# One attention head in four weighted by a power on GpSimd, values by pairs of heads, tail by halves: a transformer block on eight cores

## The chip, the cores and the metric

One Trainium2 chip, 8 cores. Each core computes two of the 16 sequences from input to output, alone, with all weights; nothing passes between cores. The metric is the device time in microseconds of the slowest core. The engines are TensorE (PE; its weight loads are shown as PEld), VectorE (DVE), ScalarE (ACT), GpSimd (POOL) and SyncE (SP), which issues the transfers.

## The reference

For each sequence of 512 tokens of 256 numbers, four residual steps:

```python
x = x + mamba_and_moe(layernorm(x))      # state-space scan over 512 inner channels, 16 states; then 8 experts, 2 of them kept per token
x = x + ffn(layernorm(x))                # 768 hidden, silu(gate) * up
x = x + attention(layernorm(x))          # 16 heads of 16
x = x + ffn(layernorm(x))                # the same weights
```

The attention is not a softmax. q and k are scaled to length one, and

```python
cos = q . k
g = arccos(clip(cos, -1 + 1e-7, 1 - 1e-7))
score = (1 + g) ** -3.2
n_r, n_c = sum(score, over keys), sum(score, over queries)
k_tilde = score / n_r / n_c
probs = k_tilde / max(sum(k_tilde, over keys), 1e-12)
out = (probs @ v) @ w_out.T + b_out
```

## The kernel before

**Two blocks.** The first block is the scan of sequence 0. The block "rest" holds everything else and weaves four streams: `l`, the scan of sequence 1; `x`, the steps by token (experts, feed-forward, q/k/v, and after the attention the output projection and the second feed-forward, for both sequences); and the attention in three streams, `m` (t_make), `a` (t_log to t_weigh) and `o` (t_sum to t_o_norm). Each engine runs its steps strictly in the order that the strings of `WEAVE` write out by hand: "x1 l2" is one step of x, then two of l. A step that an engine has no part in is not in its order. Between engines there are semaphores alone. If an instruction waits, all that stands behind it on its engine waits.

**The attention.** 32 heads (16 of each sequence) in 8 groups g of four, each group in two halves of two heads. Of a head, `head(h)` is a 128 x 2048 float32 tile; there is room for two groups. Steps of one group:

- `t_make` (h, t): PE multiplies k by q into one of two PSUM banks, DVE clips the 128 x 512 result into the head's tile. Four per head. The first waits until the values of two groups earlier have read the tiles.
- `t_log` (h), ACT: log of 1 - cos into a second tile, log of 1 + cos in place. There are two second tiles, one for even, one for odd heads, so the log of a head waits for the subtraction of two heads earlier.
- `t_diff` (h): the difference of the two logs, even heads on POOL, odd heads on DVE.
- `t_tanh`, `t_atan`, `t_log1`, `t_weigh` (g, half), ACT, 128 x 4096 each: tanh of a quarter, arctangent, log of -2 times that plus 1 + pi/2, exponential of -3.2 times that. Tanh and arctangent need other function tables than log and exponential.
- `t_sum` (four), `t_keys` (two), DVE: sums over queries, their reciprocals, and the values times these into `v_n`.
- `t_values`, PE: four heads, each 128 x 32 of weights against its 128 x 512 tile, four matmuls each, into four strips of 32 PSUM partitions. The loop takes the four heads in turn inside each token tile.
- `t_o_turn`, `t_o_norm`: copy, transpose back, divide by the sums.

**q/k sizes.** After `t_qkv` (four, one per token tile) POOL squares q and k, DVE sums (`t_squares`) and clamps (`t_sizes`), ACT takes log and exponential of the 128 x 64 sums (`t_sizes`), DVE multiplies (`t_norm`), PE transposes and DVE splits into three bf16 parts (`t_turn`); these go out to memory (`spill`) and come back stacked (`stack`, SP), and `t_make` of heads 0 or 16 can start.

**The tail.** After the last group: `t_out` (transpose of both halves), `t_out_add` (projection on PE, add on DVE, both halves), then the feed-forward: `ffn_head` of half 0 and of half 1 (statistics, rstd, norm, take), gates, ups, downs.

Of the kernel before, what the change touches and what calls it, by code (L numbers as in the profile page):

```python
# [21 lines left out]
ACT = mybir.ActivationFunctionType  # L22
# [33 lines left out]
Q_SHIFT = 2.0 ** 30  # L56
# [100 lines left out]
def serial(streams, parts):  # L157
# [95 lines left out]
def ffn_steps(n, middle=(), end=()):  # L253
# [12 lines left out]
def out_steps(s):  # L266
    q = [("t_bias", s), ("t_out", s, 0), ("t_out", s, 1), ("t_out_add", s, 0), ("t_out_add", s, 1)]
    return q + ffn_steps(NB + s)


def token_steps():

    q = []
    for s in range(NB):
        q += moe_steps(s) + ffn_steps(s, qkv_head(s, 0), qkv_head(s, 1)) + qkv_steps(s)
    for s in range(NB):
        q += out_steps(s)
    return q


def attention_streams():
# [13 lines left out]
def program(nc, io):  # L295
# [7 lines left out]
    with ExitStack() as whole:  # L303
# [213 lines left out]
        def block_of(name, streams, mamba, resident=False, starts=False, ffn=(), qkv=()):  # L517
# [7 lines left out]
            with nc.Block() as block:  # L525
# [80 lines left out]
                def _(dve):  # L606
# [300 lines left out]
                    def t_make(h, t):  # L907
# [648 lines left out]
```

## Time and profile before

| what | us |
|---|---|
| median of 3 runs (1035.17 to 1055.85) | 1038.05 |
| profiled execution | 1036.44 |
| its span, slowest core (cores 1026.5 to 1034.6) | 1034.6 |
| PE busy, x2456 | 721.8 (70%) |
| DVE busy, x903 | 730.6 (71%) |
| ACT busy, x519 | 645.1 (62%) |
| POOL busy, x173 | 342.7 (33%) |

The span runs from the first to the last instruction of the slowest core; the 1.8 us to the execution's time lie around it. Shares of busy time are means over stages with different limits: to about 210 us the first scan, to about 460 the second scan beside the first sequence's tokens, to about 700 the experts and feed-forward of the second sequence beside the first one's heads, to 966 heads, and then the tail. The stage, not the share, shows what an instruction is worth.

### The profile page before, as it was taken

The numbers are of one execution on the slowest core, as the hardware profiler recorded it, in microseconds if no ns is written. First come the engines' busy times: TensorE is split into PE (matmuls) and PEld (weight loads), VectorE is DVE, ScalarE is ACT, GpSimd is POOL, SyncE is SP. The second block draws the span as 40 slices with busy tenths as digits, with TensorE's granted clock in tenths as the row PEclk, the third lists the DMA queues.
The fourth block names the chain that finished last, engine by engine and source line by source line (L and its number), as shares of the span: only waits on it lengthen the run. The fifth ranks groups of instructions, "written<-read, shape, count | busy, mean of one in ns | idle before, by whom it ended". The sixth has DMA issues, their size and how long they took to land.

```text
span 1034.6 us, 7318 instructions; the slowest of 8 cores (1026.5 to 1034.6 us)
## 1 busy us (share of the span) xinstructions
PE 721.8 (70%) x2456; PEld 421.8 (41%) x2456; DVE 730.6 (71%) x903; ACT 645.1 (62%) x519; POOL 342.7 (33%) x173
## 2 busy tenths in 40 slices
PE   3856667599999959473799997977344476721278
PEld 1222222354656637353366664753100224501066
DVE  4498899564899999955756944678977886662431
ACT  1655432035967727100689799796899889999310
POOL 0068786200599869840300301204111301111000
PEclk9869888978999979795699997888556556956689
DMA  8330000013445323105544200000260100000000
GB/s 262 84 90 0 0 0 1 21 61 82 123 159 181 109 81 102 61 0 102 142 102 101 80 22 0 1 1 0 42 142 0 41 1 1 10 1 10 0 1 20
DMA packets 21685, 57.88 MB, mean 56 GB/s; under 512 B 3672, under 2 KB 9312, under 8 KB 21520
## 3 DMA queue, kind: packets, MB, share of 16 engines
q1 hardware_dynamic: 21648, 57.42, 20.2%
q8 instruction: 19, 0.31, 0.1%
q14 instruction: 18, 0.15, 0.1%
HBM read 53.15 MB, written 4.26 MB: 55 GB/s over the span
## 4 chain that ended last, share of the span: by engine, by line
PE 41%; ACT 16%; DVE 15%; issue 8%; DVEq 0%; ACTq 0%
PE pb L1378 9%; PE pb L1366 6%; PE pb L1419 3%; PE pa L1366 3%; DVE n_c L930 3%; ACT arena L1170 3%; ACT arena L1165 3%; ACT arena L1160 2%; DVE arena L916 2%; ACT arena L1152 2%; ACT L105 2%; PE pb L1473 2%; PE pb L1405 2%; PE pa L1405 2%; PE pb L137 1%
## 5 line engine op out<-in xcount | busy, mean ns | idle before, releaser
L1240 POOL TENSOR_TENSOR arena<-arena 128x2048 f32<-128x2048 f32 x16 | 72.4, 4522 | 342.5 <-ACT arena L1154 342.5
L1378 PE MATMUL pb<-w,h 128*128 128x256 f32 x512 | 118.3, 386 | 3.1 <-issue 3.1
L105 ACT ACT_TABLE_LOAD x77 | 98.8, 1283 | 26.9 <-PEq L452 24.9
L1214 POOL TENSOR_TENSOR arena<-arena 128x1024 f32<-128x1024 f32 x32 | 78.3, 2446 | 96.4 <-DVE arena L707 96.3
L1378 PEld LDWEIGHTS pb<-w,h 128*128 128x128 f32 x512 | 99.2, 194 | 23.8 <-issue 8.7
L1473 PE MATMUL pb<-arena 128*32 128x512 f32 x256 | 42.7, 827 | 91.5 <-DVE arena L943 91.5
L1080 ACT ACTIVATE arena<-arena,neg_a 128x511 f32<-128x511 f32 x64 | 45.9, 717 | 95.1 <-DVE arena L707 74.2
L1311 PE MATMUL pb<-arena,ident 128*128 128x512 f32 x128 | 77.8, 739 | 35.4 <-POOL arena L1214 35.4
L916 DVE TENSOR_SCALAR arena<-pb 128x512 f32<-128x512 f32 x128 | 81.9, 684 | 23.3 <-PE pb L1473 14.1
L930 DVE TENSOR_REDUCE n_c<-arena 128x4 f32<-128x2048 f32 x32 | 72.2, 2275 | 36.7 <-ACT arena L1175 36.7
L1152 ACT ACTIVATE arena<-arena 128x2048 f32<-128x2048 f32 x32 | 60.9, 1902 | 35.7 <-DVE arena L916 27.4
L1366 PE MATMUL pb<-mt,w 128*128 128x512 f32 x168 | 81.5, 624 | 2.3 <-DVE h L783 1.2
L707 DVE TENSOR_TENSOR_SCAN arena<-arena,pb 128x1024 f32<-128x1024 f32 x32 | 73.1, 2285 | 1.2 <-ACT arena L1081 0.3
L707 DVE TENSOR_TENSOR_SCAN arena<-arena,pa 128x1024 f32<-128x1024 f32 x32 | 73.1, 2285 | 1.0
L1462 PE MATMUL pb<-q_stack,k_stack 128*128 128x512 bf16 x128 | 56.6, 474 | 23.6 <-DVE arena L916 19.0
L1214 POOL TENSOR_TENSOR arena<-arena,h 128x1024 f32<-128x1024 f32 x16 | 37.6, 2352 | 78.1 <-DVE arena L707 78.1
L1154 ACT ACTIVATE arena<-arena 128x2048 f32<-128x2048 f32 x32 | 61.1, 1910 | 1.0
L1170 ACT ACTIVATE arena<-arena,acos_bias 128x4096 f32<-128x4096 f32 x16 | 58.5, 3700 | 0.1
L1473 PEld LDWEIGHTS pb<-arena 128*32 128x32 f32 x256 | 9.5, 144 | 119.8 <-DVE arena L943 93.5
L1160 ACT ACTIVATE arena<-arena 128x4096 f32<-128x4096 f32 x16 | 57.4, 3611 | 0.7 <-DVE arena L923 0.6
L1165 ACT ACTIVATE arena<-arena 128x4096 f32<-128x4096 f32 x16 | 57.1, 3606 | 0.1
L1175 ACT ACTIVATE arena<-arena 128x4096 f32<-128x4096 f32 x16 | 57.0, 3602 | 0.0
(201 smaller groups left out, 1470.9 us busy)
## 6 DMA issues: line engine op xcount, KB each, us to landing
w<-in_w SPq DMA_DIRECT2D x32, 512.0 KB, 4.7
arena<-c_rows SPq DMA_DIRECT2D x32, 512.0 KB, 3.7
q_stack<-qk_parts SPq DMA_DIRECT2D x64, 64.0 KB, 3.5
qk_parts<-arena SPq DMA_DIRECT2D x32, 96.0 KB, 2.7
k_stack<-qk_parts SPq DMA_DIRECT2D x16, 192.0 KB, 3.5
h<-c_rows SPq DMA_DIRECT2D x4, 512.0 KB, 8.0
w<-c_rows SPq DMA_DIRECT2D x4, 512.0 KB, 12.7
arena<-in_x SPq DMA_DIRECT2D x2, 512.0 KB, 4.5
```

The source lines that it names most:

```text
L105: self.act.preload_act_table_set(name)
L707: dve.tensor_tensor_scan(out=flat(state[:, i % STATES]), data0=flat(decay[:, i % DECAYS]), data1=flat(u_bank[i % 2]), initial=0.0, op0=ALU ...
L916: dve.tensor_scalar(head(h)[:, t], pf[:, i % 2], -1.0 + 1e-7, 1.0 - 1e-7, ALU.max, ALU.min).then_inc(cos_ready, 1)
L930: cht.inc(dve.tensor_reduce(n_c[:, hh], head(g * HG + hh), AX.X, ALU.add))
L1152: act.activation(log_m(h), s, ACT.Ln, scale=-1.0, bias=1.0).then_inc(logm_done, 1)
L1160: act.activation(score(g, hf), score(g, hf), ACT.Tanh, scale=0.25).then_inc(tanh_done, 1)
L1165: act.activation(score(g, hf), score(g, hf), ACT.Arctan).then_inc(atan_done, 1)
L1170: act.activation(score(g, hf), score(g, hf), ACT.Ln, scale=-2.0, bias=acos_bias[:, 0:1]).then_inc(log1_done, 1)
L1214: pool.tensor_tensor(st, st, c_rows(i), ALU.mult).then_inc(weighed, 1)
L1311: last = pe.matmul(pb[:, c % 2], ident[:], state[:, i % STATES, k], start=p == 0 and k == 0, stop=p == UNITS - 1 and k == 1)
L1366: last = pe.matmul(bank, w_1[:, k % 2, kk, f * P:(f + 1) * P], mt[:, kk], start=kk == 0, stop=kk == KD - 1)
L1378: last = pe.matmul(pd[:, j // 2, (j % 2) * D:(j % 2 + 1) * D], h1[:, k % 2, f, j * P:(j + 1) * P], w_2[:, k % 2, f, :], start=f == 0, stop ...
```

## The change

Four edits, and all orders written out anew.

1. **The last head of each group** gets its weights by a power. Tanh and arctangent stay on ACT, for the half with that head first. Then `t_power`: DVE computes the base, -2 times plus 1 + pi/2, and POOL raises it to -3.2. ACT's `t_log1` and `t_weigh` of half 1 take one head instead of two.
2. **q/k sizes**: POOL raises the sums to -0.5; ACT has no part in it any more.
3. **Values by pairs of heads**: `t_values` (g, half) waits for the keys of its half alone. Inside, the loop over heads is now the outer one. `t_make` waits for the values of its pair.
4. **Projection and feed-forward by halves**: the projection is `t_wo` on PE for both halves, `t_out_add` on DVE for half 0, then the feed-forward's head of half 0, then `t_out_add` of half 1. In each feed-forward, the turn (`ffn_take`) of half 1 comes after the gates of half 0.

```diff
@@ ffn_steps, out_steps
-    q = ffn_head(n, 0) + ffn_head(n, 1) + ffn_gates(n, 0) + ffn_ups(n, 0) + ffn_gates(n, 1) + ffn_downs(n, 0)
-    return q + ffn_ups(n, 1) + list(middle) + ffn_downs(n, 1) + list(end)
+    q = ffn_head(n, 0) + list(added) + ffn_head(n, 1)[:-1] + ffn_gates(n, 0) + ffn_head(n, 1)[-1:] + ffn_ups(n, 0) + ffn_gates(n, 1)
+    return q + ffn_downs(n, 0) + ffn_ups(n, 1) + list(middle) + ffn_downs(n, 1) + list(end)
-    q = [("t_bias", s), ("t_out", s, 0), ("t_out", s, 1), ("t_out_add", s, 0), ("t_out_add", s, 1)]
-    return q + ffn_steps(NB + s)
+    q = [("t_bias", s), ("t_out", s, 0), ("t_out", s, 1), ("t_wo", s, 0), ("t_wo", s, 1), ("t_out_add", s, 0)]
+    return q + ffn_steps(NB + s, [("t_out_add", s, 1)])
@@ attention_streams
-        angles += [(x, g, hf) for x in ("t_tanh", "t_atan", "t_log1", "t_weigh") for hf in range(2)]
-        out += [("t_sum", g, 0), ("t_sum", g, 1), ("t_keys", g, 0), ("t_sum", g, 2), ("t_sum", g, 3), ("t_keys", g, 1),
-                ("t_values", g), ("t_o_turn", g), ("t_o_norm", g)]
+        angles += [(x, g, hf) for x in ("t_tanh", "t_atan") for hf in (1, 0)] + [("t_power", h + HG - 1)]
+        angles += [(x, g, hf) for x in ("t_log1", "t_weigh") for hf in range(2)]
+        out += [("t_sum", g, 0), ("t_sum", g, 1), ("t_keys", g, 0), ("t_values", g, 0), ("t_sum", g, 2), ("t_sum", g, 3), ("t_keys", g, 1), ("t_values", g, 1),
+                ("t_o_turn", g), ("t_o_norm", g)]
@@ DVE
-                        if h % HG == 0 and t == 0 and g >= 2:
-                            dve.wait_ge(pv_mm, g - 1)
+                        if h % 2 == 0 and t == 0 and g >= 2:
+                            dve.wait_ge(pv_mm, 2 * (g - 2) + h % HG // 2 + 1)
...
+                    def t_power(h):
+                        dve.wait_ge(atan_done, 2 * (h // HG) + 1)
+                        dve.tensor_scalar(head(h), head(h), -2.0, 1.0 + math.pi / 2, ALU.mult, ALU.add).then_inc(base_ready, 1)
...
-                        dve.wait_ge(s_ready, 2 * g + hh // 2 + 1)
+                        if hh == HG - 1:
+                            dve.wait_ge(powered, g + 1)
+                        else:
+                            dve.wait_ge(s_ready, 2 * g + hh // 2 + 1)
@@ ACT
-                        chq.step(act.activation(size, size, ACT.Ln, scale=Q_SHIFT))
-                        act.activation(size, size, ACT.Exp, scale=-0.5, bias=norm_bias[:, 0:1]).then_inc(rn_ready, 1)
...
-                        act.activation(score(g, hf), score(g, hf), ACT.Ln, scale=-2.0, bias=acos_bias[:, 0:1]).then_inc(log1_done, 1)
+                        s = score(g, hf)[:, 0:2 - hf]
+                        act.activation(s, s, ACT.Ln, scale=-2.0, bias=acos_bias[:, 0:1]).then_inc(log1_done, 1)
...
-                        act.activation(score(g, hf), score(g, hf), ACT.Exp, scale=-3.2).then_inc(s_ready, 1)
+                        s = score(g, hf)[:, 0:2 - hf]
+                        act.activation(s, s, ACT.Exp, scale=-3.2).then_inc(s_ready, 1)
@@ POOL
+                    def t_power(h):
+                        pool.wait_ge(base_ready, h // HG + 1)
+                        pool.tensor_tensor(head(h), head(h), powers[:, 0:1].unsqueeze(1).to_broadcast([P, J, T]), ALU.pow).then_inc(powered, 1)
+
+                    def t_sizes(s, hf):
+                        pool.wait_ge(ss_ready, 2 * s + hf + 1)
+                        size = ss[:, toks(hf)].rearrange("p j h -> p (j h)")
+                        pool.tensor_tensor(size, size, powers[:, 1:2].to_broadcast([P, J * H]), ALU.pow).then_inc(rn_ready, 1)
@@ PE
-                    def t_values(g):
-                        pe.wait_ge(v_ready, 2 * (g + 1))
+                    def t_values(g, hf):
+                        pe.wait_ge(v_ready, 2 * g + hf + 1)
...
-                        for t in range(J):
-                            for hh in range(HG):
-                                a = hh * VW
+                        for hh in (2 * hf, 2 * hf + 1):
+                            a = hh * VW
+                            for t in range(J):
```

The new orders, spelled out at the places that matter:

```text
POOL: ... t_diff of the four heads of g, t_power of g, t_diff of the four heads of g + 1 ...
ACT, each group: t_log x4, t_tanh (g,1), (g,0), t_atan (g,1), (g,0), t_log1 (g,0), (g,1), t_weigh (g,0), (g,1)
     the feed-forward's silu of half 0 (n = 2) now between t_atan and t_log1 of group 5
DVE, end of the scan of sequence 1: t_qkv 0, t_squares, t_sizes, t_norm (0,0) and (0,1), t_turn (0,0) before y_gate 3; t_turn (0,1), then hand
     (before: hand, then t_norm (0,0) and (0,1), t_turn (0,0), (0,1), then the statistics h_stats (1))
DVE, group 3: t_power, t_o_norm 2, t_turn (1,0), (1,1), t_bias 0, t_sum (3,0), (3,1), t_keys (3,0), t_sum (3,2), (3,3), t_make 16 to 19, ...
DVE, group 4: t_power, t_out_add (0,0), ffn_stats (2,0), ffn_norm (2,0), ffn_take (2,0), t_out_add (0,1), ffn_stats (2,1),
     t_sum (4,0), (4,1), t_keys (4,0), t_sum (4,2), (4,3), t_diff 21, t_make 24, 25, t_keys (4,1), t_diff 23, ...
DVE, group 6: t_power, t_sum (6,0), (6,1), t_keys (6,0), t_sum (6,2), (6,3), t_diff 29, t_keys (6,1), ...
PE: ten more t_make of heads 8 to 10 and t_values (0,0) inside the experts; t_values (1,0), eight t_make and t_values (1,1) before the last downs of the feed-forward;
     t_values (2,0), (2,1) among t_qkv 1; t_turn (1,0), (1,1), t_values (3,0), t_make 16 ...
```

## Rows read from the trace of the kernel before

**Rows 1.** The page's first line.
```profile
span 1034.6 us, 7318 instructions; the slowest of 8 cores (1026.5 to 1034.6 us)
```

**Rows 2.** Windows: start:end, length, busy us (instructions) per engine, PEclk, DMA share, GB/s.
```profile
520.00:570.00 50.00, 50.00 (x175) 31.55 (x174) 30.69 (x46) 49.34 (x22) 0.00 (x0) 1.00 0.43 105
...
866.00:917.00 51.00, 24.64 (x122) 16.70 (x122) 33.26 (x43) 50.73 (x22) 9.07 (x2) 0.74 0.02 6
```

**Rows 3.** Timeline of ACT, 520 to 970: start, us, engine, line, operation.
```profile
763.18 1.89 ACT L1152 ACTIVATE arena<-arena 128x2048 f32<-128x2048 f32 x1
...
830.23 1.91 ACT L1152 ACTIVATE arena<-arena 128x2048 f32<-128x2048 f32 x1 [6.81 <-DVE arena L923]
...
936.52 7.12 ACT L1160 ACTIVATE arena<-arena 128x4096 f32<-128x4096 f32 x2
...
959.18 7.11 ACT L1175 ACTIVATE arena<-arena 128x4096 f32<-128x4096 f32 x2
```

**Rows 4.** The page's groups: busy us, mean ns, idle before and its releaser.
```profile
L1240 POOL TENSOR_TENSOR arena<-arena 128x2048 f32<-128x2048 f32 x16 | 72.4, 4522 | 342.5 <-ACT arena L1154 342.5
...
L930 DVE TENSOR_REDUCE n_c<-arena 128x4 f32<-128x2048 f32 x32 | 72.2, 2275 | 36.7 <-ACT arena L1175 36.7
...
L1170 ACT ACTIVATE arena<-arena,acos_bias 128x4096 f32<-128x4096 f32 x16 | 58.5, 3700 | 0.1
...
L1175 ACT ACTIVATE arena<-arena 128x4096 f32<-128x4096 f32 x16 | 57.0, 3602 | 0.0
```

**Rows 5.** Timelines of POOL and of DVE, around two subtractions on POOL (L1240).
```profile
823.50 4.49 POOL L1240 TENSOR_TENSOR arena<-arena 128x2048 f32<-128x2048 f32 x1 [4.02 <-ACT arena L1154]
...
824.05 6.09 DVE L923 TENSOR_TENSOR arena<-arena 128x2048 f32<-128x2048 f32 x1
...
931.53 4.54 POOL L1240 TENSOR_TENSOR arena<-arena 128x2048 f32<-128x2048 f32 x1 [7.18 <-ACT arena L1154]
...
934.23 1.87 DVE L956 TENSOR_SCALAR d_m<-d_m 128x16 f32<-128x16 f32 x1
...
937.57 2.28 DVE L923 TENSOR_TENSOR arena<-arena 128x2048 f32<-128x2048 f32 x1
```

**Rows 6.** Timeline of PE, 560 to 760.
```profile
609.02 3.60 PE L1366 MATMUL pa<-mt,w 128*128 128x512 f32 x8
...
632.72 3.64 PE L1473 MATMUL pb<-arena 128*32 128x512 f32 x32
...
649.91 3.24 PE L1405 MATMUL pa<-h,w_gate 128*128 128x256 f32 x8
...
701.21 3.19 PE L1434 MATMUL pa<-w_qkv,mt 128*128 128x512 f32 x4
...
734.56 1.97 PE L1449 MATMUL pa<-ident,w 128*128 128x128 f32 x8 [13.08 <-DVE w L882]
```

**Rows 7.** Timeline of DVE: end of the second scan, and t_turn of the second sequence.
```profile
461.11 0.69 DVE L727 TENSOR_TENSOR x_res<-h_in,arena 128x512 f32<-128x512 f32 x1
...
480.33 1.40 DVE L112 BATCH_NORM_STATS2 b_stats<-h_in 128x6 f32<-128x256 f32 x4
...
738.82 1.21 DVE L893 CAST arena<-pa 128x1024 bf16<-128x1024 f32 x1
...
747.07 1.23 DVE L897 TENSOR_TENSOR arena<-w,arena 128x1024 bf16<-128x1024 f32 x1
```

**Rows 8.** Timeline of the tail, all engines, 955 to 1035.
```profile
973.09 5.50 PE L1473 MATMUL pb<-arena 128*32 128x512 f32 x32 [36.80 <-DVE arena L943]
...
986.61 0.69 DVE L979 TENSOR_TENSOR x_res<-x_res,pb 128x512 f32<-128x512 f32 x1 [2.83 <-PE pb L1492]
...
989.28 0.74 DVE L112 BATCH_NORM_STATS2 f_stats<-x_res 128x6 f32<-128x256 f32 x2
...
992.40 0.69 DVE L819 COPY h<-pb 128x512 f32<-128x512 f32 x1 [0.75 <-PE pb L137]
...
996.33 5.82 PE L1405 MATMUL pa<-h,w_gate 128*128 128x256 f32 x16
```

More of the change, by code:

```diff
@@ L55 @@
 LN_EPS = 1e-5
-Q_SHIFT = 2.0 ** 30
 PARTS = 3
@@ L250, in qkv_head, with ffn_steps @@
     return [("t_stats", s, hf), ("t_rstd", s, hf), ("t_ln", s, hf), ("t_take", s, hf)]
-def ffn_steps(n, middle=(), end=()):
-    q = ffn_head(n, 0) + ffn_head(n, 1) + ffn_gates(n, 0) + ffn_ups(n, 0) + ffn_gates(n, 1) + ffn_downs(n, 0)
-    return q + ffn_ups(n, 1) + list(middle) + ffn_downs(n, 1) + list(end)
+def ffn_steps(n, added=(), middle=(), end=()):
+    q = ffn_head(n, 0) + list(added) + ffn_head(n, 1)[:-1] + ffn_gates(n, 0) + ffn_head(n, 1)[-1:] + ffn_ups(n, 0) + ffn_gates(n, 1)
+    return q + ffn_downs(n, 0) + ffn_ups(n, 1) + list(middle) + ffn_downs(n, 1) + list(end)
 def qkv_steps(s):
@@ L274, in token_steps @@
     for s in range(NB):
-        q += moe_steps(s) + ffn_steps(s, qkv_head(s, 0), qkv_head(s, 1)) + qkv_steps(s)
+        q += moe_steps(s) + ffn_steps(s, (), qkv_head(s, 0), qkv_head(s, 1)) + qkv_steps(s)
     for s in range(NB):
@@ L319, in program @@
         eps = sb("eps", [1])
-        norm_bias = sb("norm_bias", [1])
         acos_bias = sb("acos_bias", [1])
+        powers = sb("powers", [2])
         w_rt = sb("w_rt", [KD, E])
@@ L610, in _ @@
                         dve.memset(eps[:], LN_EPS)
-                        dve.memset(norm_bias[:], 0.5 * math.log(Q_SHIFT))
+                        dve.memset(powers[:, 0:1], -3.2)
+                        dve.memset(powers[:, 1:2], -0.5)
                         dve.memset(acos_bias[:], 1.0 + math.pi / 2).then_inc(setup, 1)
@@ L937, in t_keys @@
                         cht.step(dve.reciprocal(inv, inv))
-                        if hf == 0 and g >= 1:
-                            dve.wait_ge(pv_mm, g)
+                        if g >= 1:
+                            dve.wait_ge(pv_mm, 2 * (g - 1) + hf + 1)
                         cht.inc(dve.tensor_tensor(v_n[:, 2 * hf:2 * hf + 2, :, 0:DH],
@@ L945, in t_o_turn @@
                     def t_o_turn(g):
-                        dve.wait_ge(pv_mm, g + 1)
+                        dve.wait_ge(pv_mm, 2 * (g + 1))
                         if g >= 1:
@@ L985, in _ @@
                         ffn_gate=ffn_gate, ffn_up=ffn_up, ffn_down=ffn_down, t_stats=t_stats_, t_ln=t_ln, t_take=t_take, t_qkv=t_qkv, t_squares=t_squares, t_sizes=t_sizes,
-                        t_norm=t_norm, t_turn=t_turn, t_make=t_make, t_diff=t_diff, t_sum=t_sum, t_keys=t_keys, t_o_turn=t_o_turn, t_o_norm=t_o_norm, v_init=v_init,
+                        t_norm=t_norm, t_turn=t_turn, t_make=t_make, t_diff=t_diff, t_power=t_power, t_sum=t_sum, t_keys=t_keys, t_o_turn=t_o_turn, t_o_norm=t_o_norm, v_init=v_init,
                         t_bias=t_bias, t_out=t_out, t_out_add=t_out_add)
@@ L1135, in t_rstd_ @@
                         layer_rstd(chq, act, t_mv[:, toks(hf)], t_rstd[:, toks(hf)], eps[:, 0:1], t_rs)
-                    def t_sizes(s, hf):
-                        tables.use(LN_EXP)
-                        act.wait_ge(ss_ready, 2 * s + hf + 1)
-                        size = ss[:, toks(hf)]
-                        chq.step(act.activation(size, size, ACT.Ln, scale=Q_SHIFT))
-                        act.activation(size, size, ACT.Exp, scale=-0.5, bias=norm_bias[:, 0:1]).then_inc(rn_ready, 1)
                     def t_log(h):
@@ L1240, in t_diff @@
                             pool.tensor_tensor(s, s, log_m(h), ALU.subtract).then_inc(diff_pool, 1)
-                    run("pool", name, streams, sp_fix=sp_fix_, sp_inv=sp_inv, dx=dx_, weigh=weigh, t_qkv=t_qkv, t_diff=t_diff)
+                    def t_power(h):
[5 more added lines that the diff above has]
+                        pool.tensor_tensor(size, size, powers[:, 1:2].to_broadcast([P, J * H]), ALU.pow).then_inc(rn_ready, 1)
+                    run("pool", name, streams, sp_fix=sp_fix_, sp_inv=sp_inv, dx=dx_, weigh=weigh, t_qkv=t_qkv, t_diff=t_diff, t_power=t_power, t_sizes=t_sizes)
                 @block.tensor
@@ L1486, in t_out, with t_wo @@
                         transpose_tokens(pe, turned(hf), o_tok[:, toks(hf)], ident[:]).then_inc(o_turned, 1)
-                    def t_out_add(s, hf):
+                    def t_wo(s, hf):
                         pe.wait_ge(o_ready, 2 * s + hf + 1)
@@ L1498, in _ @@
                         ffn_take=ffn_take, ffn_gate=ffn_gate, ffn_up=ffn_up, ffn_down=ffn_down, t_take=t_take, t_qkv=t_qkv,
-                        t_turn=t_turn, t_make=t_make, t_values=t_values, t_o_turn=t_o_turn, t_out=t_out, t_out_add=t_out_add)
+                        t_turn=t_turn, t_make=t_make, t_values=t_values, t_o_turn=t_o_turn, t_out=t_out, t_wo=t_wo)
         block_of("first", {"l": mamba_steps(True)}, 0, resident=True, starts=True)
```

8 lines of the change are left out of this document (4 added, 4 removed), and 39 rows, old and new, of the table WEAVE.

## The prediction

> **What bounds the kernel now.** I read the stretches first, then the timeline of each engine inside them. TensorE (PE) sets the pace while the experts of the second sequence run: it is busy for all 50 us of 520 to 570 [rows 2]. ScalarE (ACT) sets it from about 763 on: 50.73 of the 51 us from 866 to 917, with PE at 24.64 [rows 2]. From 966 to the end PE and VectorE (DVE) hand over to each other. So three places decide: when ACT may start the logs of head 16 (763.18), what ACT needs for groups 4 to 7 (763.18 to 966.29, 203.1 us) [rows 3], and the tail. The span is 1034.6 [rows 1] in a run of 1036.4; the median shown, 1038.05, lies 1.6 above that. The sum is made against 1036.4 and 1.6 is added at its end.
>
> **ACT in groups 4 to 7.** Per group, one log and one exponential shrink from 4096 to 2048 elements: 3.70 and 3.60 [rows 4] become 1.91 each, as the log of one head takes now [rows 3], so 3.48, times four 13.9 us less. Against that, half 1 now goes first through tanh, and it holds the last head of the group. In the last group GpSimd (POOL) subtracts head 30 from 931.53 to 936.07, and DVE's subtraction of head 31 takes 2.28 [rows 5]. Before, tanh started at 936.52 on half 0 and hid that [rows 3]. A DVE subtraction that cannot run beside POOL's (next part) ends at 938.35, so tanh waits 1.8 a group: 7.3 more. The wait of 6.81 before 830.23 [rows 3] came from one late DVE subtraction; it goes, unless the power brings it back.
>
> **The power on POOL.** The trace has no power. Below, it cannot cost less than POOL's own two-input pass over 128x2048, 4.52 us [rows 4]. Above, I take a log of five such passes, a multiplication and an exponential of five: eleven passes, 49.7. Both ends are far off, so I take the geometric middle, X = 15 us, an estimate from that one row. The base (times -2, plus a constant) on DVE is between nothing and 2.28, what DVE takes with two inputs of this size [rows 5]; I take the 2.3.
>
> What hides it: call A the end of the arctangent of half 1. ACT then still has an arctangent of 3.6, a table load of 1.3 (936.52 to 959.18 holds two tanh and two arctangents of 3.6, the load and logs of 7.3 [rows 3]), and logs and exponentials of 3.7, 1.9, 3.6 and 1.9: 16.1. The next group's first log takes 3.8. POOL's first subtraction of the next group is queued behind the power, and ACT's third log waits for it. The power ends at A + 2.3 + X, so up to X = 17.6 that costs nothing.
>
> It is not free on DVE, though. DVE's subtraction at 824.05 took 6.09: POOL had begun one at 823.50 and ended at 827.99, and DVE ended 2.1 later. A tensor_scalar of 16 columns started at 934.23 and ended at 936.10, with POOL's end at 936.07 [rows 5]. So DVE instructions with two SBUF inputs, and tensor_scalar from SBUF, stand still until POOL's instruction ends. The Trainium skill ("SBUF — State Buffer", on the shared port pair) says the same: an exclusive lock, held for the whole instruction, and not a share of bandwidth. The trace agrees for the 4.5 us subtraction; no row shows it for a power. If a power held DVE not at all, head 16 would come at about 748 and group 4 (below) would lose nothing: some 15 us less than my sum, 1006.
>
> In two places the new DVE order runs into such an instruction soon after t_power, with much queued behind it. In group 4 it is ffn_norm (2,0); with it and behind it stand 0.7 each for the norm, a copy and an add, 1.0 for statistics [rows 8], four sums of 2.28 and keys of 0.5 [rows 4], and the subtraction of head 21 of 2.28, together 15.0, and ACT needs that subtraction for its fourth log at A + 28.6 (16.1, two logs of 3.8, POOL's 4.5 after the first of them, and the third log). This is on time up to X = 28.6 - 2.3 - 15.0 = 11.3; at 15 it costs 3.7. In group 3 it is t_o_norm (2), with t_turn (1,0), (1,1) and the sums of group 3 behind it. So ACT's stage comes to -13.9 + 7.3 - 6.8 + 3.7 = -9.7.
>
> **When head 16 may start.** Three terms, each an estimate. First, the hand-over to the second sequence: its last DVE add ends at 461.8, the statistics of its experts' input begin at 480.33 [rows 7]; in between DVE turns q and k of the first sequence. The new order does that work ahead of the scans' end and beside the output projection. The gain is between 0 and 18.5; most of the moved work still costs DVE time there, I take 7. Second, ten more of the t_make move into the experts, at 0.43 of PE each: +4.3. Third, the values.
>
> A value matmul shows as two records, and the 32 records of a group take 3.64 [rows 6]. Eight records of an ordinary 512-column matmul take 3.43 (609.02 to 612.45) [rows 6]; so four heads, in four strips of 32 columns, run side by side in eight slots of 0.43. Before, the heads alternate. After, all four matmuls of one head come before those of the next, two heads to a call. If PE lets the second head pass the waiting ones of the first, a pair takes 8 slots, 3.4 us, and a group 6.9; if not, 15 slots, 6.4, and 12.9. Below 8 it can't go, since a strip's own records follow one another. I take 8: already in the old order the two records of one matmul share a strip, and yet four heads run at once, so PE does pass waiting records by. The Trainium skill ("TensorE: Matmul & The Clock Gate", Part 3, on packing) says that matmuls start and end in program order. By that a pair would take 15 slots and the sum be that of rival 3; the 3.64 speaks against it.
>
> So the experts end at 632.7 - 7 + 4.3 + 3.4. The 17.2 us from there to the first gate at 649.91 [rows 6], in which PE and DVE alternated over makes, shrink to about 8 (a pair of values, five makes, the turn): gate at 641, 9 earlier. I let the stretch to the first qkv, 701.21 before, keep its length, a slower value step against fewer waits: 692. Then q/k sizes: ACT computed them behind the logs, and PE's turn waited 13.08 for them, to 734.56 [rows 6]; on POOL that wait goes. POOL's own price for 128x64 is under a microsecond by X. But what is late next is t_power: group 3's logs, behind t_rstd at about 689, end at 704, and A = 704 + 1.3 + 1.8 + 10.8 = 718. The power lasts to 718 + 2.3 + X = 735.3; behind it on DVE come the rest of t_o_norm 0.6, the turns 9.4 (738.82 to 748.3 before [rows 7]), the bias 1.2, and sums with keys 9.7: 756.2, then four makes 2.8: 759 instead of 763.2, so -4.2.
>
> **The tail.** Before, the adds of both halves came before half 0's statistics at 989.28; its turned copy at 992.40 ended at 993.1, 3.8 later, and the first gate waited behind half 1's turn until 996.33 [rows 8]. With half 0 first, the statistics follow the add at 986.61, so 987.3 + 3.8 = 991.1 for the gate, 5.2 earlier; half 1's turn, 0.8, now stands between the gates: -4.4. Values by pairs: before, they ran from 973.09 to 978.6 [rows 8], 12.3 after ACT's end. After, the first pair starts some 4 us after ACT's end, on a PE that has been idle, as at 973.09, where the 32 records took 5.50 instead of 3.64 [rows 6, 8]; it takes 5 to 7 us, the second then 3.4, to 12.1 to 14 behind ACT's end: +0.9. Sum -3.5. The spill and stack transfers keep their number and place.
>
> **Sum.** -9.7 - 4.2 - 3.5 = -17.4: 1019.0, with the 1.6 about **1021 us**.
>
> **Rivals.** (1) *The power is long.* From X = 11.3 two places lose 1 us per us of X (head 16, the log of head 23), from 17.6 also groups 6 and 7 and the tail, five in all. At 17.6 the gain is 17.4 - 2 x 2.6 = 12.2; it is gone at X = 20; at 24.2 the kernel is 2% slower; at 25, +25 and 1063; at 49.7, near 1186. For it: a power is more arithmetic than the subtraction of the row, and both POOL's queue and DVE's standstill multiply it. Against: no more than the distance of 24 from the 4.52 of the only row. Chance 0.24 for X over 24. (2) *The power is short*, X under 13.2: 1017 or less, 1006 at X = 4.5 (head 16 at 748.5, no wait for head 23). Chance 0.27. (3) *Values in strict order*: two groups on the way to head 16 cost 6 more each, the tail some 5 more: 1038, no change. Chance 0.15. (4) The forecast, X from 13.2 to 24 with pairs side by side: 1017 to 1059, likeliest 1021. Chance 0.34.
>
> **Numbers.** About 2% is what a measurement of this kernel tells from no change. Faster by over 2% (1017 or less): rival 2, and 0.03 for a hand-over that gains more than 7, 0.30. Slower: rival 1, 0.24. Within: 0.46. The range from 1004 to 1066 holds rivals 2 to 4 and leaves out rival 1 beyond X = 25.6, about 0.2. The forecast's own range is 1010 to 1035.
>
> **What would show it.** The duration of POOL's power on 128x2048 decides first: 15, and 17.6 as its limit. DVE instructions with two SBUF inputs ending with the power's end (t_o_norm after t_power in group 3). The 16 records of a pair of values: 3.4 us or 6.4 at the higher clock. Head 16's log at 759, tanh waiting 1.8 a group, ACT's last exponential near 952, the first gate of the tail 5 us sooner after the first add. It fails most likely by X, by a power that doesn't hold DVE, or by the hand-over at 480.

## The result, and the profile after

The changed kernel takes 3604.08 us (median of 4 runs, 3588.48 to 3615.84); the kernel before, beside it on the same chip, takes 1035.17 and 1038.05. The ratio is 3.476, 95% interval 3.465 to 3.487. I had forecast 1021, with 1066 as the upper end.

In several runs, whatever the kernel, some cores kept a lower granted clock and finished 10 to 70 us later, so times and ratios here are of the least disturbed runs, spans are means over the cores without it, and the timelines of the changed kernel are of core 3 (span 3583.3), while its page is of core 0.

The page's groups of the changed kernel, as [rows 4] showed them before:

```profile
L1245 POOL TENSOR_TENSOR arena<-arena,powers 128x2048 f32<-128x2048 f32 x8 | 2606.5, 325811 | 159.2 <-DVE arena L927 159.2
L947 DVE TENSOR_TENSOR arena<-val,n_c 128x128 f32<-128x128 f32 x16 | 1163.3, 72705 | 0.5
...
L950 DVE COPY arena<-n_c 128x8 f32<-128x8 f32 x16 | 410.4, 25651 | 0.0
L937 DVE TENSOR_REDUCE n_c<-arena 128x4 f32<-128x2048 f32 x32 | 382.7, 11980 | 22.5 <-ACT arena L1176 22.3
...
L1241 POOL TENSOR_TENSOR arena<-arena 128x2048 f32<-128x2048 f32 x16 | 72.6, 4540 | 162.4 <-ACT arena L1153 162.4
```

The first line is the whole result. One power over 128x2048 lasts 325.8 us, 72 times the subtraction of the same size in the last line (4.54, as in [rows 4]). Eight of them make 2606 us, and the kernel lost 2567. The other lines are VectorE (DVE) groups whose mean is far above what the work needs: the copy of 8 columns takes 25.7 us in the mean, the sum 11.98 where it took 2.275 before [rows 4]. Busy is not the same as working here.

The timelines of GpSimd (POOL), DVE and ScalarE (ACT) on core 3, between the experts of the second sequence and head 16:

```profile
1702.08 10.52 POOL L1250 TENSOR_TENSOR ss<-ss,powers 128x64 f32<-128x64 f32 x1 [3.05 <-DVE ss L876]
1715.07 325.81 POOL L1245 TENSOR_TENSOR arena<-arena,powers 128x2048 f32<-128x2048 f32 x1 [2.47 <-DVE arena L927]
2070.69 4.54 POOL L1241 TENSOR_TENSOR arena<-arena 128x2048 f32<-128x2048 f32 x1 [29.81 <-ACT arena L1153]
2079.25 4.53 POOL L1241 TENSOR_TENSOR arena<-arena 128x2048 f32<-128x2048 f32 x1 [4.02 <-ACT arena L1153]
2103.44 325.80 POOL L1245 TENSOR_TENSOR arena<-arena,powers 128x2048 f32<-128x2048 f32 x1 [19.67 <-DVE arena L927]
...
1715.40 325.51 DVE L963 TENSOR_SCALAR d_m<-d_m 128x16 f32<-128x16 f32 x1
2040.95 0.25 DVE L964 RECIPROCAL d_m<-d_m 128x16 f32<-128x16 f32 x1
...
2066.76 1.91 ACT L1151 ACTIVATE arena<-arena 128x2048 f32<-128x2048 f32 x1 [361.05 <-DVE arena L916]
```

From one power's start to the next it is 388.4 us: the power, and then a chain of 62.6 (DVE's waiting work, q and k on their way through memory, the logs, two subtractions on POOL, tanh, arctangent, base). The multiplication of 16 columns in `t_o_norm`, the place that the prediction named, started 0.33 us into the power and ended with it. ACT idled 361 us ahead of head 16's log, which was at 763.18 before [rows 3] and is now at 2066.76.

The hand-over to the second sequence, POOL and then DVE, core 3:

```profile
469.05 10.53 POOL L1250 TENSOR_TENSOR ss<-ss,powers 128x64 f32<-128x64 f32 x1
...
479.61 3.35 DVE L882 TENSOR_TENSOR w<-w,ss 128x1024 f32<-128x1024 f32 x1 [10.96 <-POOL ss L1250]
...
502.43 1.41 DVE L111 BATCH_NORM_STATS2 b_stats<-h_in 128x6 f32<-128x256 f32 x4
```

A power of only 64 columns takes 10.5 us, and `t_norm` waits for it with the rest of the hand-over queued behind. This is the second of two such waits; the statistics at 502.43 were at 480.33 before [rows 7].

The tail, core 3, PE and DVE, answers to [rows 8]:

```profile
3542.00 0.69 DVE L986 TENSOR_TENSOR x_res<-x_res,pb 128x512 f32<-128x512 f32 x1 [2.40 <-PE pb L1502]
3542.72 0.75 DVE L111 BATCH_NORM_STATS2 f_stats<-x_res 128x6 f32<-128x256 f32 x2
...
3545.84 0.69 DVE L819 COPY h<-pb 128x512 f32<-128x512 f32 x1 [0.75 <-PE pb L136]
...
3546.59 3.72 PE L1415 MATMUL pa<-h,w_gate 128*128 128x256 f32 x16 [0.78 <-DVE h L819]
```

Half 0's statistics now follow the first add directly, and the first gate starts 4.6 us after that add.

### The profile page after: what moved, and what is told of

Read it like the earlier page. It is cut to its first block, busy times and chain, and to the rows that moved or that the text cites. A ratio compares the mean times of both kernels' runs of the same rounds, so it can differ in the third digit from the quotient of the medians.

```text
span 3612.2 us, 7342 instructions; the slowest of 8 cores (3582.8 to 3612.2 us)
## 1 busy us (share of the span) xinstructions
PE 797.5 (22%) x2456; PEld 442.4 (12%) x2456; DVE 3232.7 (89%) x912; ACT 603.6 (17%) x502; POOL 2989.6 (83%) x185
## 4 chain that ended last, share of the span: by engine, by line
issue 42%; DVE 34%; PE 14%; ACT 2%; POOL 2%; DVEq 0%; POOLq 0%; ACTq 0%
DVE arena L950 11%; DVE h_in L127 9%; DVE d_m L963 9%; PE pb L1388 3%; PE pb L1483 2%; PE pb L1376 2%; POOL ss L1250 1%; PE pa L1376 1%; DVE arena L916 1%; PE pb L1429 1%; ACT arena L1164 1%; DVE n_c L937 1%; PE pa L1415 1%; PE pb L1415 0%; ACT arena L1170 0%
## 5 line engine op out<-in xcount | busy, mean ns | idle before, releaser
L1245 POOL TENSOR_TENSOR arena<-arena,powers 128x2048 f32<-128x2048 f32 x8 | 2606.5, 325811 | 159.2 <-DVE arena L927 159.2
L947 DVE TENSOR_TENSOR arena<-val,n_c 128x128 f32<-128x128 f32 x16 | 1163.3, 72705 | 0.5
L127 DVE TENSOR_SCALAR h_in<-x_res,f_mv,f_rstd 128x256 f32<-128x256 f32 x16 | 649.6, 40640 | 1.8 <-ACT f_rstd L121 1.8
L950 DVE COPY arena<-n_c 128x8 f32<-128x8 f32 x16 | 410.4, 25651 | 0.0
L937 DVE TENSOR_REDUCE n_c<-arena 128x4 f32<-128x2048 f32 x32 | 382.7, 11980 | 22.5 <-ACT arena L1176 22.3
L963 DVE TENSOR_SCALAR d_m<-d_m 128x16 f32<-128x16 f32 x8 | 326.7, 40842 | 0.3
L1151 ACT ACTIVATE arena<-arena 128x2048 f32<-128x2048 f32 x32 | 60.8, 1900 | 1302.6 <-POOL arena L1241 925.9
L136 PE MATMUL pb<-ident,h_in 128*128 128x128 f32 x48 | 10.0, 345 | 655.7 <-DVE h_in L127 655.7
L923 DVE TENSOR_TENSOR arena<-arena 128x2048 f32<-128x2048 f32 x16 | 119.9, 7496 | 0.0
L783 DVE TENSOR_SCALAR h<-pa,vec 128x512 f32<-128x512 f32 x22 | 93.6, 4256 | 11.9 <-PE pa L1376 11.7
L783 DVE TENSOR_SCALAR h<-pb,vec 128x512 f32<-128x512 f32 x10 | 87.5, 8753 | 6.8 <-PE pb L1376 6.7
## 6 DMA issues: line engine op xcount, KB each, us to landing
w<-c_rows SPq DMA_DIRECT2D x4, 512.0 KB, 12.8
```

What stands on the lines that cost most here:

```text
L127: last = dve.tensor_scalar(out[:, j, :], x[:, j, :], mv[:, j, 0:1], rstd[:, j:j + 1], ALU.subtract, ALU.mult)
L783: dve.tensor_scalar(h1[:, k % 2, f], UP[i % UB], v("b1", k % E * FE + f), None, ALU.add).then_inc(up_taken, 1)
L923: dve.tensor_tensor(s, s, log_m(h), ALU.subtract).then_inc(diff_dve, 1)
L937: cht.inc(dve.tensor_reduce(n_c[:, hh], head(g * HG + hh), AX.X, ALU.add))
L947: cht.inc(dve.tensor_tensor(v_n[:, 2 * hf:2 * hf + 2, :, 0:DH], val[:, g // NG, :, h * DH:(h + 2) * DH].rearrange("p j (h d) -> p h j d", ...
L950: dve.tensor_copy(v_n[:, 2 * hf:2 * hf + 2, :, DH:DH + 1], inv.unsqueeze(3)).then_inc(v_ready, 1)
```

## The experiments

The numbers of this table are means over cores, as said above, from the profiled runs, in us. Each column is read from the timeline of each core: the start of TensorE's (PE's) first gate of the second sequence, the start of ACT's log of head 16, the length from there to the end of ACT's last exponential, from that to the first gate of the tail, and the span.

| kernel | first gate | log 16 | ACT, groups 4 to 7 | to the tail's gate | span |
|---|---|---|---|---|---|
| before | 646.5 | 759.8 | 203.1 | 30.0 | 1031.3 |
| e12 tail by halves alone | 638.6 | 753.0 | 203.1 | 24.5 | 1019.5 |
| e4 heads outer alone | 651.4 | 768.9 | 215.2 | 34.8 | 1057.2 |
| e6 no powers, heads alternate | 626.9 | 760.3 | 207.7 | 23.0 | 1028.2 |
| e9 = e6, tanh order back | 627.4 | 766.0 | 201.3 | 23.0 | 1027.8 |
| e5 = e6 + sizes on POOL | 652.1 | 790.1 | 209.3 | 23.3 | 1059.4 |
| e3 = e5 + heads outer | 655.7 | 802.0 | 212.6 | 25.3 | 1076.5 |
| e2 = e3 + power, 15.0 us | 654.7 | 802.1 | 199.8 | 27.5 | 1066.1 |
| e8 = e3 + power, 49.7 us | 676.0 | 891.1 | 302.2 | 58.0 | 1289.2 |
| after = e3 + power, 325.8 us | 1268.5 | 2067.2 | 1144.9 | 334.9 | 3583.7 |
| e11 = e6 + 49.7 us that nobody waits for | 646.2 | 828.5 | 291.9 | 23.3 | 1180.3 |

**Is it the power's length?** The same place and waits with a subtraction, and with a power over fewer columns:

```diff
# e1_subtract
-  pool.tensor_tensor(head(h), head(h), powers[:, 0:1]..., ALU.pow)
+  pool.tensor_tensor(head(h), head(h), powers[:, 0:1]..., ALU.subtract)
# e2_pow92 (e8_pow310 with 310)
+  pool.tensor_tensor(head(h)[:, 0, 0:92], head(h)[:, 0, 0:92], powers[:, 0:1].to_broadcast([P, 92]), ALU.pow)
```

> The changed kernel with the power over the weights of one head in four turned into a subtraction of the same two operands (128x2048, same place, same waits). That head gets wrong weights, all else is as in the changed kernel; the two powers over the q/k sizes stay. Theory A (the eight powers of 325.8 us run one behind the other and are nearly all of the loss): the subtraction takes about 4.5 us and the time falls by 8 x 321 = 2570 us, to about 1035. Theory B (as A, but the rest of the change loses by itself: the two size powers of 10.5 us put off the hand-over to the second sequence by 47 us where I had forecast a gain of 7): about 1006 + 54 = 1060. Theory C (half or more of the loss comes from the new orders and not from the power): far above 1100.

> The changed kernel with the power taken over only 92 of the 2048 columns of its head; by the slope of the two sizes seen (0.159 us a column) it then lasts 15 us, the length that my prediction worked with. The other columns of that head keep the base instead of the weight. If the prediction's cover was right (free up to 11.3 us, then 2 us per us), this is about 15 us above the kernel with the subtraction; if nothing hides the power, 8 x 10.5 = 84 us above it. The time itself: 1021 by my sum, 1075 with the hand-over 54 us later than forecast.

> The changed kernel with the power taken over 310 of the 2048 columns of its head, so that it lasts 49.7 us: the upper bound that my prediction set. The other columns keep the base. My rival with a long power priced this at 165 us above a power of 15 us (2 us per us from 11.3, five from 17.6): about 1084 + 165 = 1250. If all eight powers stand one behind the other from 17.6 on, 8 x 32 = 257 us above, about 1340. If only the four groups behind head 16 lose, 130 above, 1215.

Measured: e1 1077.36 to 1085.27 us, ratio to before 1.0425 (1.0355 to 1.0494); e2 1072.09 and 1076.35, 1.0367 (1.0313 to 1.0420); e8 1310.35 and 1324.06, 1.2702 (1.2634 to 1.2770). Without the long power the span falls by 2515 us (3583.7 to 1068.9), nearly as much as theory A had, but to a place well above before, as theory B had it, and higher still. The page's groups give the prices, e2 and then e8:

```profile
L1245 POOL TENSOR_TENSOR arena<-arena,powers 128x92 f32<-128x92 f32 x8 | 119.9, 14988 | 156.2 <-DVE arena L927 156.2
```

```profile
L1245 POOL TENSOR_TENSOR arena<-arena,powers 128x310 f32<-128x310 f32 x8 | 398.0, 49744 | 145.7 <-DVE arena L927 145.7
```

From 64 columns (10.53) to 2048 (325.81) that is 0.159 us a column, and both lines lie on it. A power of 15.0 us is hidden: e2 is no slower than e1, whose subtraction takes 3.6 (spans 1066.1 and 1068.9; e1's is of two cores). So I had expected wrongly that e2 would lie 15 or 84 us above e1. At 49.7 the power costs 223 us against e2, or 6.4 us per us, between the 165 and the 257 that I had expected; from there to 325.8 it is another 2295, or 8.3 per us: all eight, one behind the other.

**Which waits make it cost so much?** In e11 the power runs in its place for 49.7 us, but its result goes into memory that nobody reads any more:

```diff
# e11_dead_power, on e6
+  pool.wait_ge(atan_done, 2 * (h // HG) + 1)
+  for d in (b_2[:], dead[:]):        # 256 and 52 columns
+      pool.tensor_tensor(d, acos_bias[:, 0:1]..., powers[:, 0:1]..., ALU.pow)
```

> The kernel with ScalarE on all four heads, alternating heads and sizes back on ScalarE (1032.6 us), plus a power on GpSimd at the place where the change has it, over 256 and then 52 columns (49.7 us together) into memory that nobody reads: its result is never waited for, and it starts from the arctangent without a base. Theory data (the loss is the wait for the late weights of one head): no change, 1033. Theory queue and lock (GpSimd's next subtractions stand behind it, and VectorE stands still): nearly all of what the same length cost with data, 235 us, so 1200 to 1270. If only the queue counts and VectorE runs on beside it, VectorE's instructions inside the power keep their usual durations.

Measured: 1184.20 to 1189.82 us, ratio 1.1434 (1.1394 to 1.1474), spans 152 us above e6: less than the 1200 to 1270 that I had expected of queue and standstill, and far from no change. So the queue alone costs 152 us: the next group's subtractions stand behind the power, and ACT stands behind them. That is about two thirds of the 223 us of e8. The other 71 were not taken apart. e8 also has the base on DVE ahead of the power and the wait for the late weights behind it, and it is counted from another kernel, e2, in which ACT has less to do. The timelines of POOL, ACT and DVE in e11:

```profile
947.11 41.12 POOL L1254 TENSOR_TENSOR b<-acos_bias,powers 128x256 f32<-128x256 f32 x1 [12.95 <-ACT arena L1171]
988.20 8.63 POOL L1254 TENSOR_TENSOR dead<-acos_bias,powers 128x52 f32<-128x52 f32 x1
996.79 4.50 POOL L1248 TENSOR_TENSOR arena<-arena 128x2048 f32<-128x2048 f32 x1
1005.31 4.51 POOL L1248 TENSOR_TENSOR arena<-arena 128x2048 f32<-128x2048 f32 x1 [4.03 <-ACT arena L1160]
1022.78 41.12 POOL L1254 TENSOR_TENSOR b<-acos_bias,powers 128x256 f32<-128x256 f32 x1 [12.95 <-ACT arena L1171]
...
925.71 1.91 ACT L1158 ACTIVATE arena<-arena 128x2048 f32<-128x2048 f32 x1 [26.86 <-POOL arena L1248]
...
948.53 0.17 DVE L963 TENSOR_SCALAR d_m<-d_m 128x16 f32<-128x16 f32 x1
```

A group takes 75.7 us: 49.7 and a chain of 25.9 from the power's end to the next power's start. In e6, without powers, a group takes 51.9 (207.7 for four). By these numbers, an estimate, a power that only blocks the queue is free up to 51.9 - 25.9 = 26 us. In e8, where it also waits for the base and the weights wait for it, the chain between the powers of groups 4 to 7 is 32.2 to 35.2 (core 2), and a group with a hidden power takes 50.0 (e2, 199.8 for four), which puts the limit at 15 to 18; the prediction had 17.6. The last line is a surprise: the tensor_scalar that stood still in the changed kernel takes its usual 0.17 us inside this power.

**The standstill of DVE.** Three runs: the full power in 16 pieces, the full power with its exponent in one dimension, and a short one in two dimensions.

```diff
# e10_pieces
+  for c in range(16):
+      w = head(h).rearrange("p j t -> p (j t)")[:, c * P:(c + 1) * P]
+      last = pool.tensor_tensor(w, w, powers[:, 0:1].to_broadcast([P, P]), ALU.pow)
# e13_pow_flat
+  w = head(h).rearrange("p j t -> p (j t)")
+  pool.tensor_tensor(w, w, powers[:, 0:1].to_broadcast([P, J * T]), ALU.pow)
# e14_pow_4x78
+  w = head(h)[:, :, 0:78]
+  pool.tensor_tensor(w, w, powers[:, 0:1].unsqueeze(1).to_broadcast([P, J, 78]), ALU.pow)
```

> The changed kernel with each power over 2048 columns cut into 16 instructions of 128 columns, 20.7 us each: the same work, the same result. Theory lock matters: VectorE's blocked instructions get in between two pieces, so that the work that now comes after the power (35 to 75 us a group) lies beside it, and the time falls by 100 to 400 us. Theory queue and data alone: the chain from power to power stays, and the time stays within 1% of 3604 us.

> The changed kernel with each power as one instruction over 2048 columns in a row, its exponent repeated in one dimension of 2048 instead of 4 x 512: same work, same result. In the changed kernel VectorE stood still for the whole 325.8 us; beside powers of 64 to 310 columns, and beside 16 pieces of 128, all with the exponent in one dimension, it ran at its usual pace. If the length of the instruction decides, VectorE stands still here too (t_o_norm's multiplication of 16 columns in group 3 lasts 325 us) and the time is that of the changed kernel, 3604. If the exponent's two dimensions decide, the same instruction lasts 0.17 us, and the time is that of the pieces, 3556 to 3577 or up to 1% less.

> The changed kernel with the power over 78 columns of each of the four token tiles of its head, 312 in all, operands and exponent in two dimensions (4 x 78); the other columns keep the base. It should last 50.0 us, as 310 columns in a row did (49.7, where VectorE ran on at its usual pace and the run took 1310 to 1324 us). If the two dimensions make VectorE stand still, its two-input and tensor_scalar instructions end with the power, and the time is some us above that of the 310 columns; if the length does, there is no standstill and the time is the same.

The same DVE instruction (L963) in e13 and in e10, beside the power of group 3:

```profile
1716.49 325.52 DVE L963 TENSOR_SCALAR d_m<-d_m 128x16 f32<-128x16 f32 x1
```

```profile
1678.20 0.17 DVE L963 TENSOR_SCALAR d_m<-d_m 128x16 f32<-128x16 f32 x1
...
2008.96 2.29 DVE L937 TENSOR_REDUCE n_c<-arena 128x4 f32<-128x2048 f32 x1 [312.23 <-POOL arena L1247]
```

e13 took 3591.28 and 3602.92 us and stood still as the changed kernel does, so the exponent's dimensions don't matter. In e14 the 4x78 power took 50.06 us, no DVE instruction stood still, and the spans are 1293.7 beside 1289.2 for e8. Of the two, length decides: 2048 columns in one instruction held DVE, up to 312 did not. What happens in between was not tried. Nor does every standstill last to the power's end. In the changed kernel (core 3), the power of group 5 runs from 2480.0 to 2805.8:

```profile
2495.18 229.90 DVE L947 TENSOR_TENSOR arena<-val,n_c 128x128 f32<-128x128 f32 x1
2725.01 80.85 DVE L950 COPY arena<-n_c 128x8 f32<-128x8 f32 x1
```

The multiplication ends 81 us before the power does, and the copy behind it then stands still to the end; it is the same beside five of the eight powers. Why is open.

The pieces took 3555.98 and 3577.35 us, ratio to before 3.4379 (3.4205 to 3.4552); their spans, 3539.2, are 44.5 below the changed kernel's. But a power in pieces is longer, 331.0 us instead of 325.8, which takes back 41 for eight of them: the chains between the powers add up to 337 us in the changed kernel and to 250 in e10 (cores 3 and 0). So the standstill, which made DVE look 89% busy, was worth some 86 of 2552 us. I had expected the time to fall by 100 to 400. The last line of e10 says why it is less: once the rest is done, DVE idles 312 us for the power's own result.

**What loses without the long power?** Undoing parts one at a time:

```diff
# e3_act_all: no t_power; ACT's t_log1 and t_weigh of half 1 take both heads again
# e5_act_all_inner, on e3: t_values of a pair
-  for hh in (2 * hf, 2 * hf + 1):
-      for t in range(J):
+  for t in range(J):
+      for hh in (2 * hf, 2 * hf + 1):
# e6_sizes_back, on e5: t_sizes on ACT (Ln, Exp) as before
# e9_tanh_order, on e6: t_tanh and t_atan for hf in range(2)
```

> The changed kernel with one part undone: ScalarE again takes the log and the exponential of all four heads, and there is no power over the weights. The orders, the values by pairs, the tail by halves and the q/k sizes on GpSimd stay as changed. Theory A: about 1040 (before, with small gains and losses). Theory B (the sizes lose 47 us at the hand-over): 1065 to 1085, with the statistics of the experts' input of the second sequence near 527 us instead of 480, and more than the kernel with the subtraction by what ScalarE gains there, about 10.

> As the kernel in which ScalarE takes all four heads again, but the 16 value matmul records of a pair go token tile by token tile with the two heads alternating, instead of one head after the other. If TensorE looks past only a few waiting records, a pair now takes 8 slots of 0.43 us, 3.4 us, instead of the 12 slots (5.2 us) seen in the changed kernel, and the whole is 3 to 8 us faster than the kernel beside it; if the two orders run alike, no difference.

> As the kernel in which ScalarE takes all four heads and the two heads of a pair alternate, with one more part undone: the q/k sizes are again computed by ScalarE (log, then exponential), the first two behind the last decay, the other two between the logs and the tanh of group 3. If the two size powers of 10.5 us of the second sequence stand on the way to head 16 with their whole length, head 16's log comes about 18 to 21 us earlier (788 before this, so 767 to 770) and the span falls by as much, to 1037 to 1040 on an undisturbed core, level with the kernel before. If the loss comes from the order instead, it stays near 1058.

> As the kernel beside it with the q/k sizes back on ScalarE, and with half 0 again first through tanh and arctangent. My term for that order was 1.8 us a group in the last four groups: 7.3 us faster than the kernel beside it. If ScalarE finds other work or the subtraction is early anyway, 0 to 2. With the new tail it should then be 3 to 8 us faster than the kernel before.

e3 took 1095.05 us at best with spans of 1076.5: theory B by the time, though the statistics of the second sequence come at 504 and not near 527. e5 took 1076.00 to 1084.94, spans 17.1 less than e3, over twice what I expected. e6 took 1032.64 and 1033.56, ratio 0.9962 (0.9944 to 0.9981), spans 31.2 less than e5, and head 16's log comes 29.8 earlier where I had expected 18 to 21. By the table, 25.2 of the 29.8 are there at the first gate already: the two powers over the first sequence's sizes, at the hand-over, cost most. The two waits of DVE for the second sequence's sizes, in e5 and then what took their place in e6:

```profile
746.90 2.06 DVE L882 TENSOR_TENSOR w<-w,ss 128x1024 f32<-128x1024 f32 x1 [9.12 <-POOL ss L1245]
...
761.49 1.23 DVE L882 TENSOR_TENSOR w<-w,ss 128x1024 f32<-128x1024 f32 x1 [10.64 <-POOL ss L1245]
```

```profile
713.00 0.26 ACT L1147 ACTIVATE ss<-ss 128x64 f32<-128x64 f32 x1 [7.54 <-DVE ss L879]
713.29 0.35 ACT L1148 ACTIVATE ss<-ss,norm_bias 128x64 f32<-128x64 f32 x1
...
718.90 1.23 DVE L885 TENSOR_TENSOR w<-w,ss 128x1024 f32<-128x1024 f32 x1 [0.71 <-ACT ss L1148]
```

ACT's log and exponential of 64 columns take 0.6 us together, POOL's power 10.5.

The new orders themselves cost time ahead of head 16, too, and I had overlooked that. In e6 (core 4) ACT, DVE and PE run so:

```profile
742.84 7.11 ACT L1182 ACTIVATE arena<-arena 128x4096 f32<-128x4096 f32 x2
760.78 1.91 ACT L1157 ACTIVATE arena<-arena 128x2048 f32<-128x2048 f32 x1 [10.82 <-DVE arena L919]
...
746.55 4.48 DVE L936 TENSOR_REDUCE n_c<-arena 128x4 f32<-128x2048 f32 x2 [14.71 <-ACT arena L1182]
...
751.73 6.10 PE L1486 MATMUL pb<-arena 128*32 128x512 f32 x16 [25.59 <-DVE arena L949]
```

ACT ends the weights of group 3 some 10 us earlier than before, but the log of head 16 cannot start: its `t_make` now stands behind the sums and values of group 3, and these wait for the same weights (the 16 value records then take 6.10 us, at a granted clock of 0.59). So ACT idles 10.82 us there on this core (10.8 to 10.9 on all). In the kernel before, that idle time is 0.0 on every core.

e9 took 1047.60 and 1048.92 us, ratio 1.0109 (1.0089 to 1.0128), with spans of 1027.8 in the table (the two cores that this leaves out ended last). It shows the expected gain in ACT's stage, 6.4 us (term: 7.3), but head 16 comes 5.7 later, for a reason that I did not follow up, and the spans differ by 0.4. Against e6 that is a miss, with 7.3 expected; against the kernel before, the spans are 3.5 us less, within the 3 to 8 that I had expected.

**The order of the values, and the tail, alone.** Both on the kernel before:

```diff
# e4_heads_outer
-  for t in range(J):
-      for hh in range(HG):
+  for hh in range(HG):
+      for t in range(J):
# e7_tail_halves, e12_tail_again: ffn_steps, out_steps and t_wo as in the change, nothing else
```

> The kernel before with the value loop turned alone: one head's four token tiles, then the next head's, all four heads in one call. If TensorE looks past about four waiting records, the 32 records of a group take 20 slots of 0.43 us (8.6 us) instead of 8 (3.64 us), 5 us a group where nothing hides it, and the kernel is 10 to 20 us slower. In strict order it would be 29 slots, 12.4 us; if waiting records are passed freely, 8 slots and no change.

> The kernel before with one part of the change alone: output projection and feed-forward head by halves (half 0's add and statistics ahead of half 1's add, half 1's turn between the gates). Weights, sizes, values and orders are as before. My term was 4.4 us less, all of it between the first output add and the first gate of the last sequence; in the changed kernels with a short power that stretch looked 7 us shorter. If the same order costs time in the earlier feed-forward blocks, less than 4 or nothing.

> Once more the kernel before with only the output projection and the feed-forward head by halves, for an interval: 1025 us as in its first run, 1.1 to 1.2% faster than the kernel before. If the first run was a lucky one, level with it.

e4 took 1063.02 to 1066.44 us, ratio 1.0259 (1.0229 to 1.0288), more than the 10 to 20 us that I had expected. Its 32 value records, and the 16 of a pair in e3 and in e5, all at a granted clock of 1.00 (2.4 GHz):

```profile
631.89 8.86 PE L1473 MATMUL pb<-arena 128*32 128x512 f32 x32
```

```profile
606.92 5.37 PE L1478 MATMUL pb<-arena 128*32 128x512 f32 x16 [0.95 <-DVE arena L946]
```

```profile
608.17 3.63 PE L1478 MATMUL pb<-arena 128*32 128x512 f32 x16 [0.95 <-DVE arena L946]
```

At 0.43 us a slot these are 20, 12 and 8 slots; the old order has 8 slots for 32 records (3.64 [rows 6]). The starts of the single records show how the slots fill. In e3 four records start alone (606.92 to 608.23), then four times two at once, then four alone: 12 slots. In e4 it is four alone, twelve times two at once, four alone: 20. The rows don't name a record's head; read as the last four of one head beside the first four of the next, they fit a PE that looks past about four waiting records and no further. That is an inference: no row shows such a queue.

e7 took 1024.68 us; e12, the same kernel, took 1023.22 to 1024.49, ratio 0.9869 (0.9838 to 0.9899). This version beats both kernels, the one before by 1.3%. Its tail, DVE and PE on core 0:

```profile
978.31 0.69 DVE L979 TENSOR_TENSOR x_res<-x_res,pb 128x512 f32<-128x512 f32 x1 [3.01 <-PE pb L1492]
979.03 0.75 DVE L112 BATCH_NORM_STATS2 f_stats<-x_res 128x6 f32<-128x256 f32 x2
...
982.15 0.69 DVE L819 COPY h<-pb 128x512 f32<-128x512 f32 x1 [0.75 <-PE pb L137]
...
982.89 3.72 PE L1405 MATMUL pa<-h,w_gate 128*128 128x256 f32 x16 [0.78 <-DVE h L819]
```

From the first add to the first gate it is 4.6 us, where it was 9.7 before (986.61 to 996.33 [rows 8]). From ACT's end to the gate it is 5.5 less (30.0 to 24.5 in the table). Another 6.8 lie ahead of head 16: the edit gives the feed-forwards of the tokens the same order, and the second sequence's first gate comes 7.9 earlier. I had not costed that at all.

## Why the prediction was wrong

**The power's price.** This is the step that failed: "Above, I take a log of five such passes, a multiplication and an exponential of five: eleven passes, 49.7." The upper bound was no bound. It counted steps of arithmetic as passes of a subtraction; the power takes 325.8 us, 72 passes. From that bound came the 15 us, the 0.24 for rival 1, and the range's upper end. Nothing in the trace of before held a power of any size, so no row could bound it, and I set a bound all the same. What the runs show in its place is 0.159 us a column, and eight powers in a queue that the rest of each group waits for.

**Rival 1 happened, far beyond where I looked.** Its limit of 17.6 fits: 15 us are hidden (e2), and the chain from power to power puts the limit at 15 to 18. The lower limit, 11.3, rested on DVE standing still until the power's end; beside the 92 columns of e2 DVE ran on, so no run tests it for 2048 columns in 15 us. (Its A + 28.6 adds up to A + 28.2.) Rival 1's slope was too low: I gave 165 us for 15 to 49.7, and e8 costs 223. I charged one power on the way to head 16, that of group 3. The table shows 89 us there for 32.1 us over the limit, so nearly three of the four powers that lie ahead of head 16. Beyond 49.7 it is eight, and I had five.

**The sizes.** "POOL's own price for 128x64 is under a microsecond by X" failed by the same step. At 10.5 us each, two powers stand in DVE's way at the hand-over and two between the projections and head 16: 31.2 us (e5 against e6), most of it from the first two.

**If X had been 15** (e2, whose power covers 92 columns only), the forecast was 17.4 below before; the measured spans are 34.8 above. By stage:

| | forecast | e2 against before | what differs |
|---|---|---|---|
| log of head 16 | -4.2 | +42.3 | sizes 29.8 (e5, e6), values 11.9 (e3, e5), the rest +0.5 (e6) |
| ACT, groups 4 to 7 | -9.7 | -3.3 | smaller passes -12.8 (e2, e3), tanh order +6.4 (e6, e9), value order +3.3 (e3, e5); -0.2 is left over |
| tail, to the end of the span | -3.5 | -4.2 | to the first gate -2.5, where the halves alone give -5.5 (e12); behind the gate -1.7 |

**What held.** ACT's relief: -13.9 and +3.7 forecast, -12.8 measured. The tanh order: +7.3 forecast, +6.4. The tail by halves: -4.4 forecast, 5.1 less between the first add and the gate. DVE standing still in `t_o_norm` of group 3 until the power's end, as said.

**The hand-over.** The 7 us that I gave it did not come. In e6, with the sizes back on ACT, the statistics of the second sequence start at 479.2 against 477.2 before (means of all cores), and with the sizes on POOL at 503.8 (e5). The first gate still comes 19.6 earlier in e6 where I had 9, but 7.9 of that the halves give alone (e12). Nothing of it reaches head 16: the log comes 0.5 later than before, since the new order of group 3 lets ACT idle 10.8 us there. That the gate came out earlier than forecast was luck, not the hand-over.

**The values.** "I take 8" of 8 to 15 slots was wrong; it is 12. Rival 3's strict order, 15, is wrong too. The Trainium skill ("TensorE: Matmul & The Clock Gate", Part 3, on packing) says that matmuls start and end in program order. The traces here don't agree: strict order would need 15 slots for a pair and 29 for four heads, and they took 12 (e3) and 20 (e4).

**The lock.** The Trainium skill's rule ("SBUF — State Buffer", on the shared port pair), an exclusive lock held for the whole instruction, agrees with the 325.51 us beside a power of 2048 columns. It does not agree with 0.17 us beside powers of 92 to 312 columns, nor with the multiplication that ends 81 us before the long power does. Either way it was a side matter: some 86 us of 2552.

## What to carry over

An operation that the trace doesn't hold has no upper bound from rows of other operations, whatever arithmetic one counts; the cheapest remedy is to run one instruction of it at two sizes before moving work onto it. Work put into an in-order queue sets a period of its own length plus the chain behind it, and costs nothing until that period passes the one of the engine that leads; past that it counts nearly once for every time it is issued, also beside stages that look covered. In these runs, matmuls into different strips overlapped fully only where neighbours in program order went to different strips. And work that comes earlier gains nothing if, in an order written by hand, a step that waits for something later stands ahead of what the leading engine needs next.

## What I had not expected of the hardware

A power on GpSimd takes 0.159 us a column on 128 partitions: 10.5 us for 64, 15.0 for 92, 49.7 for 310, 325.8 for 2048, where a subtraction of 2048 takes 4.5. Cut into 16 instructions it takes 331.0. One instruction of 2048 columns holds VectorE's tensor_scalar, copies and two-input operations until its end (325.51 us) or for a long part of it (229.90, ending 81 before the power); instructions of up to 312 columns of the same power let them pass at their usual pace, 0.17 us for 16 columns. The order in which value matmuls are issued changes 16 records from 3.63 us to 5.37, with the same strips and data.
